# A two-list mixture-of-experts kernel: part of the second list is numbered and loaded while the first one runs

### What does this kernel compute?

```python
def reference(x, adj, L0_gnn_W, L0_gnn_a, ...):      # x: 64 x 128 x 128, adj: 64 x 128 x 128
    # graph attention over each of the 64 groups of 128 tokens
    h = _layernorm(x)
    Wh = jnp.einsum('bnd,fd->bnf', h, W)
    e = (Wh @ a1)[:, :, None] + (Wh @ a2)[:, None, :]
    e = jnp.where(e > 0, e, 0.2 * e)
    attention = jax.nn.softmax(jnp.where(adj > 0, e, NEG_INF), axis=-1)
    x = x + jnp.einsum('bij,bjf->bif', attention, Wh)
    # mixture of 16 experts, the best two of each token
    h = _layernorm(x)
    probs = jax.nn.softmax(jnp.einsum('bsd,de->bse', h, gate_w) + gate_b, axis=-1)
    top_probs, top_idx = jax.lax.top_k(probs, 2)
    top_probs = top_probs / jnp.sum(top_probs, axis=-1, keepdims=True)
    # dispatch[b, s, e]: top_probs at the two chosen experts, 0 elsewhere
    hidden = _silu(jnp.einsum('bsd,edh->bseh', h, w1)) * jnp.einsum('bsd,edh->bseh', h, w2)   # 128 -> 256
    expert_out = jnp.einsum('bseh,eho->bseo', hidden, w3)                                      # 256 -> 128
    return x + jnp.einsum('bseo,bse->bso', expert_out, dispatch)
```

### Which lines change?

The order of the tiles of list 1 behind the first 16 is by halves: first the tiles that hold rows of the first half of the tokens (at most 48 tiles with the first 16, that is 12 quads), then the rest. After those 12 quads every such token's row stands in list 2's buffer, and 16 full tiles of list 2 are known from the counts at half the tokens. SyncE loads these 16 tiles into a free part of R while quads 13 and later of list 1 run; GpSimd sends quad 12 and later only after they have landed. The last three quads of list 1 are loaded to fresh places too. The table of list 2 is made in two parts, so there are four tables and not three. List 1 is no longer a loop on any engine, and TensorE, ScalarE and VectorE pass from quad 19 of list 1 to quad 0 of list 2 as from one quad to the next. SyncE's weight copy for a quad of list 2 is issued one quad later against the row loads.

```diff
+    NQX = 3
     LAG, NO = 3, 3
     assert (NQ - 2) % RB == 0 and RB % 2 == 0 and NQA == RB - 2
+    NQH = -(-(FIRST[EARLY] * GG + NE) // QT)
     assert FIRST[EARLY] * GG >= RB * QT
+    assert NQH == 2 * RB and (RB + NQX + NQA) * QT <= NG
...
-        TABLE_N = (32, 64, 96)
-        TABLE_AT = ((384, 448), (128, 192), (256, 352))
-        TABLE_FIRST = (0, NTA, NT)
+        TABLE_N = (32, 64, 32, 96)
+        TABLE_AT = ((384, 448), (128, 192), (128, 192), (128, 224))
+        TABLE_FIRST = (0, NTA, NT, NT + NTA)
...
-        def list_run(eng, quad, peel=False):
-
-            quad(0, 0, 0, first=True)
-            if peel:
-                for q in range(1, RB + 1):
-                    quad(q, q, 0)
-            with eng.Fori(1 if peel else 0, (NQ - 2) // RB) as r:
-                for at in range(1, RB + 1):
-                    quad(r * RB + at, at, r)
-            quad(NQ - 1, 1, (NQ - 2) // RB, last=True)
+        def sends(slot):
+            return 2 * uses(slot) - (1 if slot < NQA else 0)
+
+        def first_row(c, q, at):
+
+            if isinstance(q, int) and c == 0 and q >= NQ - NQX:
+                return (RB + q - (NQ - NQX)) * QT
+            if isinstance(q, int) and c == 1 and q < NQA:
+                return (RB + NQX + q) * QT
+            return at % RB * QT
+
+        def before_it(c, q, at):
+
+            if c == 1 and isinstance(q, int) and q == 0:
+                return 0, NQ - 1, 1
+            return c, q - 1, at + RB - 1
+
+        def behind_it(c, q, at, nth):
+
+            if c == 0 and q == NQ - 1:
+                return 1, 0, 0, 0
+            return c, q + 1, (at + 1) % RB, nth + (at + 1) // RB
+
+        def list_run(eng, quad, c):
+
+            quad(0, 0, 0, first=(c == 0))
+            for q in range(1, NQ - 1 if c == 0 else RB + 1):
+                quad(q, (q - 1) % RB + 1, (q - 1) // RB)
+            if c == 1:
+                with eng.Fori(1, (NQ - 2) // RB) as r:
+                    for at in range(1, RB + 1):
+                        quad(r * RB + at, at, r)
+            quad(NQ - 1, 1, (NQ - 2) // RB, last=(c == 1))
...
             def load_quad(c, q, slot, nth):
 
                 blocks = values(mybir.EngineType.SP, BLK, q * QT + c * NT, QT, ZBLK)
-                if later(nth, 1):
-                    sp.wait_ge(sent[slot], (nth + c * uses(slot)) * (16 * QT))
+                at = first_row(c, q, slot)
+                if later(nth, 1) and at < RB * QT:
+                    sp.wait_ge(sent[slot], nth * (16 * QT) if c == 0 else (nth + (sends(slot) - uses(slot))) * (16 * QT))
                 for k in range(QT):
-                    sp.dma_start(rows[:, slot * QT + k, :], xs[c][bass.ds(blocks[k] * P, P), :]).then_inc(xs_in[slot], 16)
+                    sp.dma_start(R[:, at + k, :], xs[c][bass.ds(blocks[k] * P, P), :]).then_inc(xs_in[slot], 16)
...
-            def looped_loads(c):
-
-                with sp.Fori(1, (NQ - 2) // RB) as r:
-                    for b in range(RB):
-                        load_quad(c, r * RB + (b + 2), (b + 2) % RB, r + (b + 2) // RB)
-                        load_up(r * RB + (c * NQ + b + 2), b % 2)
+            def load_ahead():
+
+                sp.wait_ge(table_ready, 3)
+                blocks = [values(mybir.EngineType.SP, BLK, q * QT + NT, QT, ZBLK) for q in range(NQA)]
+                for slot in range(RB):
+                    sp.wait_ge(sent[slot], NQH // RB * 16 * QT)
+                sp.wait_ge(pad_in[1], 16 * NE)
+                for q in range(NQA):
+                    for k in range(QT):
+                        sp.dma_start(R[:, first_row(1, q, q) + k, :], xs[1][bass.ds(blocks[q][k] * P, P), :]).then_inc(ahead_in, 16)
...
-            for q in range(NQA, RB):
-                load_quad(0, q, q, 0)
+            for q in range(NQA, NQH + NQA):
+                load_quad(0, q, q % RB, q // RB)
                 load_up(q, q % 2)
-            for q in (RB, RB + 1):
-                load_quad(0, q, q - RB, 1)
+            for q in (NQH + NQA, NQH + NQA + 1):
+                load_quad(0, q, q % RB, q // RB)
+            load_ahead()
+            for q in range(NQH + NQA, NQ):
+                if q >= NQH + NQA + 2:
+                    load_quad(0, q, q % RB, q // RB)
                 load_up(q, q % 2)
-            looped_loads(0)
-            sp.wait_ge(table_ready, 3)
-            for q in (NQ, NQ + 1):
+            sp.wait_ge(table_ready, 4)
+            for q in range(NQ, NQ + NQA - 1):
                 load_up(q, q % 2)
-            sp.wait_ge(pad_in[1], 16 * NE)
             for slot in range(RB):
                 sp.wait_ge(sent[slot], 16 * QT * uses(slot))
-            for q in range(2):
-                load_quad(1, q, q, 0)
-            for n in range(RB):
-                load_quad(1, n + 2, (n + 2) % RB, (n + 2) // RB)
-                load_up(NQ + n + 2, n % 2)
-            looped_loads(1)
+            for q in range(NQA, RB + 2):
+                load_quad(1, q, q % RB, q // RB)
+                load_up(NQ + q - 1, (q - 1) % 2)
+            with sp.Fori(1, (NQ - 2) // RB) as r:
+                for b in range(RB):
+                    load_quad(1, r * RB + (b + 2), (b + 2) % RB, r + (b + 2) // RB)
+                    load_up(r * RB + (NQ + b + 1), (b + 1) % 2)
+            load_up(2 * NQ - 1, 1)
             for slot in range(RB):
-                sp.wait_ge(sent[slot], 2 * 16 * QT * uses(slot))
+                sp.wait_ge(sent[slot], 16 * QT * sends(slot))
+            sp.wait_ge(ahead_sent, 16 * NTA)
...
             def turn_rows(c, q, slot, nth):
                 qa = q + c * NQ
-                pe.wait_ge(xs_in[slot], (nth + c * uses(slot) + 1) * (16 * QT))
+                at = first_row(c, q, slot)
+                if c == 1 and isinstance(q, int) and q < NQA:
+                    pe.wait_ge(ahead_in, 16 * NTA)
+                else:
+                    loads = nth + 1 if c == 0 else nth + (sends(slot) - uses(slot) + 1)
+                    pe.wait_ge(xs_in[slot], loads * (16 * QT))
                 if c or later(q, 1):
                     pe.wait_ge(xT_ready, qa)
-                turn(XP, lambda k: rows[:, slot * QT + k, 0:D], xs_turned)
+                turn(XP, lambda k: R[:, at + k, 0:D], xs_turned)
...
+                if c == 0 and q in (1, 2, 3) and k == 0:
                     turn_table(q, o)
...
+                            if c == 0 and q == NQA - 2:
                                 act.wait_ge(table_ready, 2)
-                            if c == 0 and at == RB:
-                                act.wait_ge(table_ready, 3)
+                            if c == 0 and q == RB:
+                                act.wait_ge(table_ready, 4)
...
+            def spread(l, n, part=0):
+
+                e = slice(part * NE, (part + 1) * NE)
                 step(V.tensor_tensor(t_ee[:], e_before[:], per_expert(n, NE), ALU.mult))
...
+                step(V.tensor_reduce(t_s[:, l, 0, e], t_ee[:], AX.X, ALU.add))
+                step(V.tensor_tensor(t_s[:, l, 1, e], t_s[:, l, 0, e], n, ALU.add))
+                if part:
+                    step(V.tensor_scalar(t_s[:, l, 0:2, e], t_s[:, l, 0:2, e], t_s[:, l, 1, NE - 1:NE], None, ALU.add))
+
+            def used(c, l):
+
+                step(V.tensor_scalar(t_cut[:], t_s[:, l, 0:2, 0:NE], float(NTA), None, ALU.min))
+                step(V.tensor_tensor(t_used[:, c, :], t_cut[:, 1, :], t_cut[:, 0, :], ALU.subtract))
...
+                    step(V.scalar_tensor_tensor(t_half[:], t_full[:, 0, :], 1.0, t_ceil[:, 0, :], ALU.add, ALU.min))
+                    step(V.tensor_tensor(t_left[:, 0, :], t_half[:], t_used[:, 0, :], ALU.subtract))
+                    step(V.tensor_tensor(t_left[:, 1, :], t_ceil[:, 0, :], t_half[:], ALU.subtract))
+                    for part in range(2):
+                        spread(1, t_left[:, part, :], part)
...
+                if q == 2 and k == 0:
+                    used(1, 2)
+                    step(V.tensor_tensor(t_left[:, 0, :], t_ceil[:, 1, :], t_used[:, 1, :], ALU.subtract))
+                    spread(3, t_left[:, 0, :])
+                if q == 2 and k == 1:
+                    step(V.tensor_tensor(t_start[:, 0, :], e_base[:, 0:NE], t_used[:, 1, :], ALU.add))
+                    step(V.tensor_tensor(s_jump[:, 0:NE - 1], t_start[:, 0, 1:NE], t_start[:, 0, 0:NE - 1], ALU.subtract))
+                    passed(3, t_left[:, 0, :], s_jump[:], NE)
+                if q == 2 and k == 2:
+                    step(V.tensor_tensor(b_no[:, 1:2], tile_no[:], t_used[:, 1, 0:1], ALU.add))
+                    columns(3, b_no[:, 1:2], NE)
...
+                r = R[:, first_row(c, q, slot) + k, :]
                 to, source, most = (xs[1], r, XROWS - 1) if c == 0 else (out_rows, r[:, D:2 * D], NG * P - 1)
                 at = ROW2 if c == 0 else DEST
                 pool.indirect_dma_start(to, bass.IndirectOffsetOnAxis(ap=r[:, at:at + 1].bitcast(U32), axis=0), source, None,
```

(108 more changed lines are left out.)

28 lines of the change are left out of this document (6 added, 22 removed).

### What does the profiler show before the change?

How to read it: one execution, slowest core, us unless ns; L and a number is a source line. 1 busy time by engine, 2 the same in 40 slices (tenths; PEclk the granted TensorE clock), 3 DMA queues, 4 the chain that set the end, 5 groups by cost and what they waited for, 6 DMA issues and landing times.

```text
span 446.9 us, 11494 instructions
## 1 busy us (share of the span) xinstructions
PE 376.0 (84%) x2984; PEld 348.9 (78%) x2994; DVE 249.2 (56%) x978; ACT 233.1 (52%) x583; POOL 257.5 (58%) x284
## 2 busy tenths in 40 slices
PE   6889879788886768906999999994599999999990
PEld 2677758676765668906999999993599999999990
DVE  3689798989767857601444444442044444444440
ACT  2589758675654654402555555551255555555540
POOL 6132314587860677772666667666056665766673
PEclk9999969998966958956999999997699999999997
DMA  3553524465637426888788788841576776776510
GB/s 101 165 143 108 164 65 132 150 187 174 226 128 197 161 84 216 288 287 262 256 267 272 256 258 262 268 155 40 169 233 220 231 227 214 218 228 219 194 34 0
DMA packets 75547, 83.35 MB, mean 187 GB/s; under 512 B 10564, under 2 KB 60111, under 8 KB 75504
## 3 DMA queue, kind: packets, MB, share of 16 engines
q1 hardware_dynamic: 66032, 61.58, 45.2%
q0 software_dynamic: 9472, 21.26, 13.8%
HBM read 36.06 MB, written 28.94 MB: 145 GB/s over the span
## 4 chain that ended last, share of the span: by engine, by line
PE 63%; DVE 13%; issue 6%; SPq 6%; DMA 5%; ACT 3%; POOL 2%; POOLq 0%; DVEq 0%; ACTq 0%
PE bank L499 31%; PE bank L512 14%; PE bank L371 7%; SPq L303 3%; DMA shared<-in_adj_dram 3%; PE bank L419 3%; PE bank L421 3%; PE bank L428 2%; ACT R L559 2%; DVE stats L688 2%; DVE h L698 2%; DVE R L744 1%; SPq L215 1%; PE bank L396 1%; DMA R<-sorted_rows 1%
## 5 line engine op out<-in xcount | busy, mean ns | idle before, releaser
L499 PE MATMUL bank<-xT,w_t 128*128 128x128 f32 x1280 | 173.3, 280 | 2.6 <-issue 1.5
L499 PEld LDWEIGHTS bank<-xT,w_t 128*128 128x128 f32 x1280 | 159.2, 196 | 4.1 <-issue 3.6
L931 DVE TENSOR_TENSOR prob<-hT,bank 128x256 f32<-128x256 f32 x160 | 67.4, 421 | 131.9 <-ACT hT L632 130.6
L632 ACT ACTIVATE hT<-bank 128x256 f32<-128x256 f32 x160 | 61.3, 383 | 111.3 <-PE bank L499 108.9
L1039 POOL DMA_INDIRECT out_dram<-R x80 | 78.2, 978 | 52.1 <-issue 32.6
L1039 POOL DMA_INDIRECT sorted_rows<-R x80 | 78.4, 980 | 42.3 <-issue 32.6
L512 PE MATMUL bank<-W,prob 128*128 x640 | 98.3, 278 | 0.5 <-DVE prob L931 0.4
L512 PEld LDWEIGHTS bank<-W,prob 128*128 128x128 f32 x640 | 84.9, 194 | 1.0 <-issue 1.0
L1014 POOL DMA_INDIRECT sorted_rows<-R,ROW x64 | 63.0, 985 | 22.2 <-issue 17.3
L371 PE MATMUL bank<-ident,R 128*128 128x128 f32 x224 | 38.8, 301 | 39.2 <-DMA R<-sorted_rows 25.1
L1005 POOL TENSOR_TENSOR rstd<-var_eps,half_neg 128x4 f32<-128x4 f32 x32 | 32.5, 1024 | 66.2 <-DVE var_eps L704 66.1
(11 more groups left out here) (129 smaller groups left out, 378.1 us busy)
## 6 DMA issues: line engine op xcount, KB each, us to landing
R<-sorted_rows SPq DMA_DIRECT2D x160, 130.0 KB
w_t<-W SPq DMA_DIRECT2D x80, 256.0 KB
W<-in_L_ffn_w_dram SPq DMA_DIRECT2D x48, 128.0 KB, 3.1
sorted_rows<-pad SPq DMA_DIRECT2D x34, 130.0 KB, 3.0
R<-in_x_dram SPq DMA_DIRECT2D x16, 256.0 KB, 2.9
shared<-in_adj_dram SPq DMA_DIRECT2D x16, 256.0 KB, 3.3
sorted_rows<-R POOLq DMA_INDIRECT x80
out_dram<-R POOLq DMA_INDIRECT x80
```

The costliest lines, as they stand in the source:

```text
L499: ins = nc.tensor.matmul(H[k][:, m * P:(m + 1) * P], w_t[:, par, k, m * P:(m + 1) * P], xT[:, par, k * P:(k + 1) * P], start=True, stop=True)
L632: nc.scalar.activation(sil[:, k, :], H[k][:, 0:HC * P], ACT.Silu).then_inc(silu_ready, 1)
L931: V.tensor_tensor(hidT[:, k, :], sil[:, k, :], H[k][:, HC * P:2 * HC * P], ALU.mult).then_inc(hid_ready, 1)
```

### How long did it take before?

| what | value |
|---|---|
| median of 3 runs | 446.28 us |
| profiled execution | 448.62 us, of it a span of 446.9 us |
| TensorE busy | 376.0 us (84%) |
| GpSimd busy | 257.5 us (58%) |
| VectorE, ScalarE busy | 249.2 us, 233.1 us |
| one quad of list 1 in the middle (its turning at 282.57, the next at 288.37) | 5.80 us |
| last down product of list 1, first turning of list 2 | 306.2 us, 316.95 us |
| last send of list 2 begins | 440.34 us |

### What did the forecast say?

TensorE was taken to set list 1's pace at 5.8 us a quad. Its break was moved, not removed: quad 3 of list 2 at about 336.7 against 336.5, then the same 17 quads, so 446.0 us, between 441.0 and 450.0.

### Faster or slower?

The kernel now needs 0.69% more time.

The changed kernel takes 449.21 us, median of 12 runs (447.17 to 451.26), against 446.32 us (445.02 to 447.63) before on the same chip: ratio 1.0069 with a 95% interval of 1.0049 to 1.0089. It is 2.9 us slower, by the interval 2.2 to 4.0.

The account below looks back on a forecast made before the run.

Parts of the forecast that it names:

- the wait between the lists: TensorE's 10.7 us standstill between list 1 and list 2, claimed to go because quads 0 to 3 are loaded early.
- a standstill at quad 3 of list 2: TensorE due at quad 3 at about 328 but its weights landing at 334.5, so about 6 us of standstill.
- one chain: Early tiles landed at about 286, 32 sends 1.28 us apart until 326, then SyncE's loads, quad 3's weights at 334.5.
- the slow restart: TensorE at quad 3 of list 2 restarting at half clock after its standstill, costing some 2 us.
- behind quad 3 both kernels do the same: After the break at quad 3 of list 2 both kernels were claimed to do the same 17 quads.
- The rival that the prediction named: Slowed early loads or longer table arithmetic delay list 1 by 3 us, giving 449.5 us; slower overall had chance 0.33.
- loops taken out may give some tenths: List 1 without loops was claimed to save possibly some tenths.

### Why it came out slower and not equal

The cause of the measured outcome: the change gained nothing in the two lists (235.9 us from the turning of quad 4 of list 1 to the last send, 235.6 before), and it made the end of the program 2.6 us longer. The span ends when GpSimd's DRAIN ends, an instruction that each engine has in the program's closing line; it takes 11.26 us with the change and 8.65 us without. The measured difference is 2.9 us (449.2 against 446.3 us, by the interval 2.2 to 4.0), so the 2.6 us of the DRAIN are nearly all of it; the 0.3 us of the lists are less than such a stretch differs between executions (235.5 to 236.8 us in three kernels with the same work). What in the change lengthens the DRAIN stays open in part, see below.

**That the wait between the lists goes: right.** It was 10.7 us and TensorE now passes from list to list without one.

**That it comes back as a standstill at quad 3 of list 2: right.** The forecast followed one chain: GpSimd may not send quad 12 of list 1 until the sixteen early tiles have landed; 32 sends then remain at 1.28 us each; SyncE waits for the last of them, loads the rows of quad 4 and only behind them the weights of quad 3. It gave a start of quad 3 at 334.5 us, which is 129.8 us behind the turning of quad 4 of list 1 in the profile before; measured 331.86 - 201.40 = 130.5. One of its sums is off: 318.8 + 3 x 5.8, the start of quad 3 before the change, is 336.2 us and not 336.5 (measured 336.29), so the chain gave 0.5 us more than before and not 0.2. Runs bore the chain out from both sides. With the early loads issued two row loads sooner the kernel took 442.3 us, 6.6 us less than the changed kernel by the ratios, although TensorE stood still for longer in list 1. With the weights of quads 16 and 17 ahead of them it took 453.3 us, 4.6 us more. With the hold on GpSimd taken out it took 444.8 us beside 447.2 for the kernel before, and no wait was left in list 2. TensorE's 5.6 us at quad 16 of list 1 cost nothing in the changed kernel: GpSimd is still 9.7 us behind VectorE at the last send of list 1.

**That the slow restart costs some 2 us: right in kind.** The first tile took 1.98 us and the turning 1.06 us behind the 5.2 us standstill, with a granted clock of 0.53 (of 2.4 GHz, so nearly all at 1.2 GHz); at full clock they take 1.06 and 0.60. Quad 5 of list 2 was turned 138.9 us behind the turning of quad 4 of list 1, 138.3 before the change: the changed kernel is 0.6 us behind there, and 0.3 us at the last send.

**That behind quad 3 both kernels do the same: here the forecast failed.** It held for the 17 quads from quad 3 of list 2 on. It did not hold for what follows the last send, which the sum left out and so took as equal: 9.1 us of the span after, 6.6 before. The profile's busy times do not show it, for a DRAIN isn't counted as busy. The rival that the prediction named, slower loads or table arithmetic delaying list 1 by 3 us, gave 449.5 us and so nearly the measured time, but by luck: that was not what happened, the 2.6 us came from the program's end. Two explanations were tried and fell. It is not code length: the kernel before with list 1 unrolled had the short DRAIN and took the time of before. It is not how many semaphores the sends signal: one less in the changed kernel left 11.26 us, one more in the old one 8.64. The kernel before with GpSimd's new constants, a wait and the separate semaphore for the sends of quads 0 to 3 of list 2 had 11.26 us; the changed kernel had 11.26 us too with the constants made by VectorE, and with the hold taken out. So of GpSimd's parts the separate semaphore is what is left, if a single one is the cause. It wasn't changed alone, and two things go with it in all eight kernels with the long DRAIN: two new buffers in SBUF and SyncE's waits for that semaphore. Which of these makes the DRAIN longer, and how, stays open.

**That loops taken out may give some tenths:** not seen. Unrolling alone gave a ratio of 0.9991 (0.9965 to 1.0017).

### What carries over to other kernels?

When a wait is removed, follow what was put in its place to every engine that it holds: an engine that needs 1.28 us per send where 1.45 us are given cannot make up 20 us of hold within 32 sends, and whoever waits for its last send inherits the delay. Count the span to its very end, closing instructions of each engine included, and compare profiles from a common point and not by their spans: here the spans of single executions had the wrong sign. Where two kernels tie, the order of issue on one queue can decide: moving sixteen loads ahead of eight turned 0.7% slower into 0.8% faster.

### What did the hardware show that was not expected?

GpSimd's last DRAIN took 8.64 to 8.65 us in the three kernels of this case that had it short and 11.26 us in the eight that had it long, each to within 0.01 us, whatever the length of the lists (230.0 to 243.6 us); it ended 4.2 us (before) and 6.7 us (after) behind the moment when SyncE saw the last data land. On TensorE, VectorE and ScalarE the same closing DRAIN took 0.39 to 0.61 us. The Trainium skill, in "VectorE: DVE Perf Modes", section "The DRAIN you can't avoid", tells of boilerplate DRAINs from before and behind the kernel, constant at about 12 ns on all five engines and some 57 to a kernel. The traces here have two on each engine. Near the start they took 7 to 10 ns on four engines and 0.17 us on GpSimd; the closing one of GpSimd took 720 to 940 times 12 ns, and whether it is one of the kind that the page means is not shown.

A send counts as busy for 0.98 us, but SyncE's load that waited for the last one began 326.79 - 324.11 = 2.7 us behind its start, and 3.1 us before the change. The Trainium skill, in "Perfetto Trace Analysis", section "DMA Instruction — SWDGE (GPSIMD)", says that the profiler's end of such an instruction is when the last DSP has generated its descriptors, not when the data have moved; the trace agrees in that the load begins 1.7 us and more behind the end of the 0.98 us.

Behind its standstills of 4.9 us and more (up to 14.8 us) TensorE came back slow: 1.66 to 2.08 us for a first tile, 1.11 or 1.12 us for a first turning, against 1.06 and 0.60 at full clock. With the weights of quad 3 of list 2 issued earlier it stood still for 3.1 us, and the turning behind that took 0.66 us; in the changed kernel with the new constants and fresh rows taken back, a standstill of 2.7 us was followed by a turning of 0.66 us and one of 2.0 us by a tile of 1.16 us. So a microsecond or two of the loss at a long standstill is the restart, and these three short ones had next to none.
